# Second feed-forward: r and v of six blocks by seven half-size products in place of eight

### What does this kernel compute?

```python
def ffn(x, W_r, W_k, W_v, mu_r, mu_k):          # x: (8, 4096, 1024)
    x_prev = shift_by_one_token(x)
    xr = mu_r * x + (1.0 - mu_r) * x_prev
    xk = mu_k * x + (1.0 - mu_k) * x_prev
    r = sigmoid(xr @ W_r.T)
    k = xk @ W_k.T
    return r * (square(relu(k)) @ W_v.T)         # all weights 1024 x 1024

x = x + 0.5 * ffn(layernorm(x))
x = x + attention(layernorm(x))                  # 16 x 64 projections, one causal softmax over D = 1024
x = x + 0.5 * ffn(layernorm(x))                  # the same weights; the change is here
```

### What was edited?

For blocks 9 to 14, r and v are made by the seven-product form (Strassen-Winograd) on 2 x 2 halves: tokens 256 + 256, contraction 512 + 512, output columns 512 + 512. Each of the 7 products is made for two groups of 128 tokens (q = 0, 1), 4 matmuls of 512 columns each: 56 matmuls for r and 56 for v, where there were 64 and 64. k is as before. Products 1, 6, 7, 4 of one q add up in one PSUM bank; ScalarE copies the partial sum to SBUF after 1, 6 and 7, and VectorE combines the copies with products 2, 3 and 5. VectorE also makes four activation sums for r and for v in each block. GpSimd makes eight weight sums once, around block 8, and in each block three 512-wide multiplications per q ahead of the additions to x. The order of TensorE, VectorE and ScalarE follows one list (ORDER2), with two products of v left for the middle of the next block's k. Block 15 keeps the old form.

```diff
+def second_order():
+    order, behind = [], []
+    for n in range(NB + 1, 2 * NB):
+        order += [("k", n, 0), ("k", n, 1)] + behind[:1] + [("k", n, 2)] + behind[1:]
+        order += [("k", n, oc) for oc in range(3, 7)]
+        if n == 2 * NB - 1:
+            return order + [("k", n, 7)]
+        order += [("r", n, 0, 1), ("k", n, 7)] + [("r", n, 0, p) for p in (6, 2, 5, 7)]
+        for (a, i), (b, j) in ((("r", 0), ("r", 1)), (("r", 1), ("v", 0)), (("v", 0), ("v", 1))):
+            order += [(b, n, j, 1), (b, n, j, 2), (a, n, i, 4), (b, n, j, 6), (b, n, j, 5), (a, n, i, 3), (b, n, j, 7)]
+        behind = [("v", n, 1, 4), ("v", n, 1, 3)]
...
+        if n == NB + 1:
+            for key in ORDER2:
+                if key[0] == "k":
+                    put(key, (late if n == key[1] else (2, 3, 6, 0, 4, 7, 5, 1))[key[2]])
+                else:
+                    what, m, q, p = key
+                    put(("W", what, m, q, p), {1: 4, 6: 4, 7: 4, 4: 4, 2: 6, 5: 0, 3: 0}[p] + q)
...
@@ GpSimd @@
+                    wait_full(e, ("O", 0))
+                    pool_weight_sums(e, "r", wr_ld, 0, 4)
...
             elif what == "v":
                 pool_add(e, NB, i)
+                if i % 2 == 1:
+                    pool_weight_sums(e, "v", wv_ld, i - 1, i + 1)
+    def pool_weight_sums(e, what, landed, lo, hi):
+        w = c3(F2["w" + what], 1024)
+        b11, b12, b21, b22 = w[:, 0:4, 0:512], w[:, 0:4, 512:1024], w[:, 4:8, 0:512], w[:, 4:8, 512:1024]
...
+        for dst, a, b, need in ((t1, b12, b11, 0), (t3, b22, b12, 0), (t2_, b22, t1, 1), (t4, b21, t2_, 3))[lo:hi]:
...
+            e.tensor_sub(dst, a, b).then_inc(t_done, 1)
+    def pool_gated(e, n, q):
+        k, u = n - NB - 1, 6 * (n - NB - 1) + 3 * q
+        r, r2 = r_buf(n, q), r_buf(n, q + 2)
+        e.wait_ge(sig_done, 4 * k + 2 * q + 2)
+        wait_emptied(e, ("W", "v", n, q, 2))
+        e.tensor_tensor(r[:, 0:512], r[:, 0:512], part2[1][q][:], ALU.mult).then_inc(mul_done, 1)
+        wait_emptied(e, ("W", "v", n, q, 5))
+        e.tensor_tensor(r2[:, 512:1024], r2[:, 512:1024], part2[7][q][:], ALU.mult).then_inc(mul_done, 1)
+        e.wait_ge(mul_done, u + 2)
+        wait_emptied(e, ("W", "v", n, q, 4))
+        pool_sum(e, n, q + 2, 4 * n + 2 * q)
+        wait_emptied(e, ("W", "v", n, q, 3))
+        e.tensor_tensor(r[:, 512:1024], r[:, 512:1024], part2[6][q][:], ALU.mult).then_inc(mul_done, 1)
+        e.wait_ge(mul_done, u + 3)
+        pool_sum(e, n, q, 4 * n + 2 * q + 1)
...
@@ TensorE @@
+    def pe_product2(e, what, n, q, p):
+        b, f = wait_bank(e, ("W", what, n, q, p))
...
+        if k == 0 and q == 0 and p in (4, 5, 6, 7):
+            e.wait_ge(t_done, sums_before(what) + {5: 1, 7: 2, 6: 3, 4: 4}[p])
+        if q == 0 and p in (3, 5, 6, 7):
+            e.wait_ge(s_done, sums_before(what, n) + {5: 1, 6: 2, 7: 3, 3: 4}[p])
...
+        for c in range(4):
...
+            i = e.matmul(bank(b), left, right, start=(p in (1, 2, 5) and c == 0), stop=(c == 3),
+                         skip_group_check=(p in (3, 4, 6, 7)))
+        i.then_inc(f, 1)
...
@@ VectorE @@
+    def dve_sums2(e, what, n):
...
+        s1, s2_, s3, s4 = (s2[what][:, i] for i in range(4))
+        e.tensor_add(s1, a21, a22).then_inc(s_done, 1)
+        e.wait_ge(s_done, k + 1)
+        e.tensor_sub(s2_, s1, a11).then_inc(s_done, 1)
+        e.tensor_sub(s3, a11, a21).then_inc(s_done, 1)
+        e.wait_ge(s_done, k + 2)
+        e.tensor_sub(s4, a12, s2_).then_inc(s_done, 1)
+    def dve_combine(e, what, n, q, p, of):
+        wait_emptied(e, ("W", what, n, q, of))
+        b, h = wait_filled(e, ("W", what, n, q, p))
+        if what == "v":
+            t = part2[of][q]
+            e.scalar_tensor_tensor(t[:], b, 0.5, t[:], ALU.mult, ALU.add).then_inc(h, 1)
+            return
...
+        e.tensor_add(r_buf(n, m)[:, lo:lo + 512], b, part2[of][q][:]).then_inc(h, 1)
+    def dve_half_gate(e, n, q):
...
+        e.scalar_tensor_tensor(r, b, 0.5, r, ALU.mult, ALU.mult).then_inc(h, 1)
     def dve_ffn2(e):
+        wait_full(e, ("O", 0))
+        dve_sums2(e, "r", NB + 1)
+        dve_diff_all(e, NB + 2)
+        for key in ORDER2:
...
+            at = (what, q, p)
+            if at == ("r", 0, 2):
+                dve_xk(e, n + 1, 0, 2)
+            elif at == ("r", 0, 7):
+                dve_xk(e, n + 1, 2, 4)
+            elif at == ("r", 1, 2):
+                dve_sums2(e, "v", n)
+            elif at == ("r", 0, 3):
+                dve_xk(e, n + 1, 4, 6)
+            elif at == ("v", 0, 2):
+                dve_xk(e, n + 1, 6, 8)
+            elif at == ("v", 0, 7):
+                dve_xr(e, n + 1, 0, 2)
+            elif at == ("v", 0, 3):
+                dve_xr(e, n + 1, 2, 4)
+            elif at == ("v", 1, 3):
+                dve_xr(e, n + 1, 4, 8)
+                if n + 2 < 2 * NB:
+                    dve_sums2(e, "r", n + 1)
+                    dve_diff_all(e, n + 2)
...
@@ ScalarE @@
+    def act_part(e, what, n, q, p):
+        if what == "v":
+            wait_emptied(e, ("W", "r", n, q, {1: 2, 6: 3, 7: 5}[p]))
+        elif n > NB + 1:
+            e.wait_ge(mul_done, 6 * (n - NB - 2) + 3 * q + {1: 1, 7: 2, 6: 3}[p])
+        b, h = wait_filled(e, ("W", what, n, q, p))
+        e.activation(part2[p][q][:], b, AF.Identity, scale=0.5 if what == "v" else 1.0).then_inc(h, 1)
+    def act_half_gate(e, n, q):
...
+        e.activation(r_buf(n, q + 2)[:, 0:512], b, AF.Sigmoid).then_inc(h, 1)
+    def act_sigmoid(e, n, q, p):
+        wait_emptied(e, ("W", "r", n, q, p))
+        r = r_buf(n, q)[:] if p == 3 else r_buf(n, q + 2)[:, 512:1024]
+        e.activation(r, r, AF.Sigmoid).then_inc(sig_done, 1)
     def act_ffn2(e):
...
+            if at == ("r", 1, 6):
+                act_sigmoid(e, n, 0, 5)
+            elif at == ("r", 1, 7):
+                act_sigmoid(e, n, 0, 3)
+            elif at == ("v", 0, 6):
+                act_sigmoid(e, n, 1, 5)
+            elif at == ("v", 1, 1):
+                act_sigmoid(e, n, 1, 3)
```

### What did one profiled run look like?

How to read it: one execution, slowest core, us unless ns; L and a number is a source line. 1 busy time by engine, 2 the same in 40 slices (tenths; PEclk the granted TensorE clock), 3 DMA queues, 4 the chain that set the end, 5 groups by cost and what they waited for, 6 DMA issues and landing times.

```text
span 1436.0 us, 20491 instructions; the slowest of 8 cores (1432.9 to 1436.0 us)
## 1 busy us (share of the span) xinstructions
PE 1406.2 (98%) x6656; PEld 645.3 (45%) x6656; DVE 682.5 (48%) x1283; ACT 530.1 (37%) x863; POOL 367.7 (26%) x450
## 2 busy tenths in 40 slices
PE   4999999999999999999999999999999999999998
PEld 2444444444444444444444444444444444444443
DVE  5777888862300015334424435354467645544442
ACT  4636554545222224232332233332335423333322
POOL 5065555534300000001101101011234332322331
PEclk9999999999999999999999999999999999999999
DMA  9876657528730002444334524556597643444431
GB/s 198 158 191 162 161 149 175 144 62 163 149 56 0 1 0 48 90 116 96 85 93 96 126 68 109 125 131 140 127 186 236 180 138 111 119 133 148 147 105 71
DMA packets 205512, 172.12 MB, mean 120 GB/s; under 512 B 170448, under 2 KB 170448, under 8 KB 205408
## 3 DMA queue, kind: packets, MB, share of 16 engines
q1 hardware_dynamic: 179632, 92.05, 28.2%
q0 software_dynamic: 25312, 78.66, 20.1%
q10 hardware_dynamic: 464, 0.11, 0.0%
HBM read 92.38 MB, written 58.75 MB: 105 GB/s over the span
## 4 chain that ended last, share of the span: by engine, by line
PE 91%; DVE 4%; issue 1%; DMA 1%; POOL 1%; ACT 1%; SPq 0%; DVEq 0%; POOLq 0%; ACTq 0%
PE ps L850 15%; PE ps L869 15%; PE ps L697 14%; PE ps L704 14%; PE ps L691 13%; PE ps L838 8%; PE ps L826 8%; PE ps L813 4%; DMA xs<-x 1%; DVE xr L941 1%; DVE bn L913 1%; DVE xk L941 1%; ACT xn L1195 0%; DVE r L1037 0%; DVE xr L932 0%
## 5 line engine op out<-in xcount | busy, mean ns | idle before, releaser
L869 PE MATMUL ps<-V,pT 128*128 128x512 bf16 x1056 | 233.1, 379 | 0.0
L850 PE MATMUL ps<-K,Q 128*128 128x512 bf16 (+3 forms) x1152 | 233.1, 361 | 0.0
L691 PE MATMUL ps<-xk,wk 128*128 128x512 bf16 x1024 | 226.7, 381 | 5.0 <-DVE xk L941 3.8
L697 PE MATMUL ps<-wr,xr 128*128 128x512 bf16 x1024 | 226.1, 379 | 0.0
L704 PE MATMUL ps<-wv,relu 128*128 128x512 bf16 x1008 | 222.8, 379 | 2.1 <-DVE r L1037 1.6
L1332 ACT ACTIVATE pc<-ps,nmax 128x512 bf16<-128x512 f32 (+1 forms) x144 | 93.6, 651 | 272.7 <-DVE nmax L1106 187.5
L850 PEld LDWEIGHTS ps<-K,Q 128*128 128x128 bf16 x1152 | 110.5, 98 | 122.2
L691 PEld LDWEIGHTS ps<-xk,wk 128*128 128x128 bf16 x1024 | 100.1, 98 | 126.8 <-issue 9.0
L869 PEld LDWEIGHTS ps<-V,pT 128*128 128x128 bf16 x1056 | 102.3, 98 | 120.8 <-issue 0.3
L697 PEld LDWEIGHTS ps<-wr,xr 128*128 128x128 bf16 x1024 | 100.1, 98 | 120.9
L704 PEld LDWEIGHTS ps<-wv,relu 128*128 128x128 bf16 x1008 | 98.4, 98 | 121.8 <-issue 3.5
(11 more groups left out here) (73 smaller groups left out, 1100.5 us busy)
## 6 DMA issues: line engine op xcount, KB each, us to landing
x<-S_x SPq DMA_DIRECT2D x64, 512.0 KB, 4.4
xs<-x SPq DMA_DIRECT2D x32, 512.0 KB, 5.1
S_x<-xs POOLq DMA_DIRECT2D x32, 512.0 KB, 3.7
S_x<-x POOLq DMA_DIRECT2D x32, 512.0 KB, 4.6
out<-x POOLq DMA_DIRECT2D x30, 512.0 KB, 3.2
S_n<-xn POOLq DMA_DIRECT2D x32, 256.0 KB, 5.9
wk<-wk POOLq DMA_DIRECT2D x16, 256.0 KB, 8.0
wr<-wr POOLq DMA_DIRECT2D x16, 256.0 KB, 11.4
```

Source lines behind the costliest of these rows:

```text
L691: return e.matmul(bank(b), c3(F["wk"], 1024)[:, c, 128 * oc:128 * oc + 128], c3(xk_buf(n))[:, c, :], start=(c == 0), stop=(c == 7))
L697: t = e.matmul(bank(b + h), c3(F["xr"][n % 2])[:, c, 128 * m:128 * m + 128], c3(F["wr"], 1024)[:, c, 512 * h:512 * h + 512], start=(c == 0 ...
L850: t = e.matmul(bank(p)[:, 0:w], q3[:, k, 128 * (i % 4):128 * (i % 4) + 128], K[:, c, k, 0:w], start=(k == 0), stop=(k == 7 and c < len(wid ...
L869: t = e.matmul(bank(p + h), c3(pT[g % RING], 128)[:, j, :], V[:, 4 * c + j, 512 * h:512 * h + 512], start=(a == 0 and j == 0), stop=(a == ...
```

### What were the times without the change?

| | |
|---|---|
| measured, 3 runs | 1437.95 us median (1437.23 to 1441.42) |
| profiled execution, slowest of 8 cores | span 1436.0 us (cores 1432.9 to 1436.0) |
| TensorE matmul busy | 1406.2 us, 98%, 6656 matmuls |
| VectorE / ScalarE / GpSimd busy | 682.5 / 530.1 / 367.7 us |
| chain that ended last | PE 91%, DVE 4%, others 1% each or less |
| mean granted TensorE clock of a core | 0.999 to 1.000 |

### What was expected?

TensorE was taken to bound the second feed-forward: 1437.95 - 20.7 (96 matmuls fewer) + 2.4 (stalls) + 0.5 (weight sums slowing VectorE) = 1420.2 us, with a range of 1416 to 1430.

### What happened to the run time?

Slower: a run takes 1.8% more time than it did.

The changed kernel takes 1464.82 us (median of 4 runs, 1464.57 to 1465.77) against 1437.93 us: ratio 1.0185, 95% interval 1.0171 to 1.02. It is 26.9 us slower, where 17.7 us less had been forecast.

What follows compares the result with a forecast made beforehand.

Steps and rivals of the forecast that it cites:

- its 2.9 us for stalls: Blocks 9 to 14 and the weight sums: 2.4 us of stall in all, plus 0.5 us for slowing VectorE.
- 96 matmuls less are worth 20.7 us: Second feed-forward, six blocks: 16 of 192 matmuls fewer in each, 96 x 0.216 = 20.7 us, all on the path.
- ScalarE's copies, at 0.6 us each and 21 us a block: Each changed block: twelve ScalarE copies of about 0.6 us, with sigmoids in pieces; about 21 us of ScalarE work.
- VectorE at 32 to 35 us of 38, with 0.4 us of stall a block: Each changed block: VectorE dense at 32 to 35 of 38 us; 0.4 us stall a block, 2.4 us in all.
- that slower xk: VectorE in each changed block: xk may also go at xr's 1.0 us, as GpSimd works beside it longer.
- the stall between r's and v's products, behind a sigmoid: Between r1's second product and v0's first: VectorE about 2 us behind, a sigmoid ahead of v0's first copy; 0.4 us a block.
- 0.5 us for what the weight sums slow: GpSimd's weight sums, about 5 us each, some 45 us before TensorE reads them: 0.5 us for what they slow in VectorE.
- The forecast's way to the slow side: VectorE's in-order list, slowed by GpSimd, becomes the bound at 42 us a block, about 1441 us; chance of slower 0.05.

### Why was the prediction wrong?

**The main cause.** The change put two batches of arithmetic with SBUF operands on GpSimd, and while GpSimd runs such an instruction, VectorE's instructions with two SBUF inputs stand still. VectorE's xk and xr then come late, and TensorE waits and often goes on at a lower clock. With only the new multiplications cut to 16 columns, the kernel took 1439.3 us instead of 1464.8: 25.5 us. With GpSimd's additions to x in the same blocks, 9 to 14, also cut, nothing more was gained (1439.3 us). With three fills in place of each weight sum on top, it took 1427.8 us: 11.5 us more. With one fill for each sum, so that block 8's additions to x came earlier, it took 1417.6 us: 10.2 us more. The three fills held GpSimd 4.5 us longer than the sums had done, so these last two steps give what the sums cost only together, 21.7 us. All steps together are the whole way from 26.9 us slower to 20.3 us faster than before. Without its 2.9 us for stalls the forecast of 1420.2 us is 1417.3, so nearly the whole miss of 44.6 us lies in what these two batches hold up.

The page "SBUF — State Buffer" of the Trainium skill, section "Who interferes with whom", says that a VectorE instruction with two SBUF inputs contends with a GpSimd instruction that reads SBUF, not with one that only writes it, and that the pair of ports the two engines share is an exclusive lock. The runs agree: eight xk instructions took 20.5 us beside sums and additions, and 5.39 us beside fills on GpSimd, and the longest xk took 4.53 us beside sums of about 4.5 us. Fills were tried in place of the weight sums only. In the blocks the multiplications were made shorter, which takes away their reading and their time alike; that their reading counts is taken over from the fills.

**Right: TensorE bounds this part, and 96 matmuls less are worth 20.7 us.** With fills for the weight sums and GpSimd's arithmetic in the blocks cut to 16 columns, the kernel took 1417.6 us against 1437.9 before, 20.3 us less, in blocks of 38.15 and 38.42 us where 38.0 had been forecast for the matmuls.

**Right: ScalarE's copies, at 0.6 us each and 21 us a block.** They measured 595 ns, and ScalarE was busy for 20.9 us a block.

**Wrong: VectorE at 32 to 35 us of 38, with 0.4 us of stall a block.** The forecast's terms make about 30 us (19.9 before, 8 for the new work, 2.1 for eight xk at 1.0 us in place of 0.74) and not 32 to 35, and VectorE did measure 30.5 us with GpSimd's additions whole and the new multiplications cut; with both cut it was 27. What failed is the hold: the six new multiplications had no term in VectorE's time beyond that slower xk. They brought VectorE to 38.2 us in a block that stretched to 42.9, 7.7 us a block, and cost the kernel 25.5 us where 2.4 had been put down for stalls. The forecast took at most 1.0 us for an xk or xr, from an average over a block in which GpSimd worked 12 us of 41. With GpSimd at 20.5 us a block, xr took 1.81 us on average. The average was used as a price, where it was a mixture of 0.74 us beside an idle GpSimd and up to the whole length of a GpSimd instruction, and more, beside a busy one.

**Wrong: where the hold falls.** The forecast looked for the stall between r's and v's products, behind a sigmoid, and put it at 2.4 us in all six blocks. It was there, at 5.6 us. The larger one was for xr, 11.6 us over five blocks, and had no term. GpSimd's multiplications and additions for a block run in a chain right when VectorE makes the last four xr, which TensorE needs next: for block 12 these four took 8.70 us, where eight took 5.39 us beside an idle GpSimd. In block 12, TensorE waited 2.66 us and then had 0.63 of full clock for 4 us.

**Wrong: 0.5 us for what the weight sums slow.** The forecast asked when TensorE reads the sums, and there was room for that. It didn't ask what VectorE was doing meanwhile: the difference and xk of block 9, on the path to block 9's k with 2.7 us to spare (in the kernel before, xk ended at 1137.7 us and k began at 1140.4). They grew by 3.4 and 13.7 us, and TensorE waited 14.5. The kernel before with nothing but the eight sums added, used by nobody, took 1455.0 us against 1437.8: 17.2 us.

**Not seen: the place in the list.** GpSimd's sums of r stood ahead of block 8's first additions to x, which release the buffers for the next sigmoids, and those release the PSUM banks for block 9's k. In the changed kernel this lies inside the longer wait for xk: the first of these sigmoids ended about 1 us after TensorE had run out of work, and k could start 13.5 us later still. In the kernel with three fills for each sum, which keep GpSimd 4.5 us longer, TensorE waited 5.0 us for it. A kernel whose sums read nothing but last as long as before was not run, so the 1 us is an estimate from the trace of the changed kernel.

**Named, with too small a chance and price.** The forecast's way to the slow side was VectorE slowed by GpSimd, at 42 us a block and 1441 us. The mechanism was the right one and the block took 42.9 us; the 14.5 us at block 9 were not in it. It got a chance of 5%, though the trace of the kernel before had the same instruction at two speeds, 742 ns for xk and 1006 ns for xr, with GpSimd's additions falling beside the second.

### What carries over to other kernels?

Before work goes to a GpSimd that looks idle, mark which VectorE instructions with two SBUF inputs will run beside it, and price each at the whole length of the GpSimd instruction that it meets, not at an average from a quieter stretch. Where one form of VectorE instruction has two speeds in a trace, find out what lay beside the slow ones before adding more of it. Work that is done only once still has to be placed: ask what stands behind it in the same list, and which engine's last instruction before the next stage it meets.

### What did the runs show of the hardware?

VectorE's busy time holds its standing still. The same list of instructions showed 27, 30.5 and 38.2 us a block as GpSimd's arithmetic went from cut to additions only to whole, and no idle time told of it. Instructions with a PSUM operand were not held: 685 ns with GpSimd at its busiest and 687 with its arithmetic cut.

What is held ends right behind the instruction that holds it. Of the eight xk ahead of block 9, five met one GpSimd instruction each and ended 0.55 to 0.56 us after it, the longest after 4.53 us; three fell into gaps between GpSimd's instructions and took 0.74 us. The first of block 12's last four xr met two multiplications without a gap between them and ended only behind the second, after 3.38 us.

GpSimd is held too. VectorE's difference of 5.73 us ahead of block 9 ended 2.16 us behind the third weight sum, and the fourth, which had begun meanwhile, took 5.93 us where the third took 4.06.

A wait can cost more than its length. Behind the 2.7 us wait for xr in block 13, eight k matmuls took 3.43 us; behind a wait of 2.62 us in block 11 they took 1.89 us:

```profile
1259.05 1.89 PE L777 MATMUL ps<-xk,wk 128*128 128x512 bf16 x8
...
1343.99 1.02 PE L1025 MATMUL ps<-wr,xr 128*128 128x512 bf16 x4 [2.71 <-DVE xr L1065]
1344.85 3.43 PE L777 MATMUL ps<-xk,wk 128*128 128x512 bf16 x8
```

Read one by one in block 13, the four matmuls right behind the wait start 0.215 us apart, and from the second k matmul on they start 0.427 us apart. "TensorE: Matmul & The Clock Gate" of the Trainium skill (section "Wait — 56ns, not 53.3ns?") gives 426.7 ns from start to start for 512 columns at 1.2 GHz and 215.7 at 2.4 GHz. The trace agrees with both. In the kernel before with the sums added, the 14.5 us wait was followed by 2.8 us of such loss. Why the clock fell behind some waits of 2.4 to 2.7 us and not behind others, these runs do not show.
